# An embedding-and-MLP kernel: a fourth PSUM bank for x, compares split by chunk, the dense load moved, the third transposes split

### What does this kernel compute?

```python
e = jnp.stack([tbl_0[ids[:, 0]], tbl_1[ids[:, 1]],
...
combined = jnp.concatenate([sparse_x, dense_x[:, None, :]], axis=1)
interact = jnp.einsum('bfd,bgd->bfg', combined, combined)
return interact[:, _TRIU_I, _TRIU_J]
...
h = jnp.concatenate([z, r_dense_x], axis=1)
h = jnp.maximum(h @ W_top1 + b_top1, 0.0)     # 479 x 512
h = jnp.maximum(h @ W_top2 + b_top2, 0.0)     # 512 x 256
y = h @ W_top3                                # 256 x 1
```

### What does the change do?

The row numbers, until now copied to a PSUM bank of their own (`row_ps`), stay in SBUF. The bank becomes the fourth of `x_ps`. A piece of a one-hot matrix, until now one VectorE operation over up to four chunks with two tensor inputs, is made by one operation for each chunk, with the row numbers of the chunk as one value per partition. The load of the second block's dense features moves from behind all the weight loads into the fourth slot of their sequence, and the later weight loads move back by one slot. The third transposes of a tail, which turn two blocks of `z` in one step with a wait between them, become two steps.

```diff
--- before.py
+++ after.py
@@ -110,8 +110,9 @@
     layer = {kind: [(part, "hi", k) for k in range(n) for part in ("hi", "lo")]
              + [("hi", "lo", k) for k in range(n)] for kind, n in (("h1", n_kz), ("h2", m1))}
     layer["h1"].insert(0, ("w", "x", 0))
-    parts = {"cols": 1, "zt": 1, "h1": -(-len(layer["h1"]) // 2), "h2": -(-len(layer["h2"]) // 2), "y": 1}
-    tail_steps = [(key, part) for key in tail for part in range(parts[key[0]])]
+    parts = {(kind, j): len(z_blocks[j]) if kind == "zt" else -(-len(layer[kind]) // 2) if kind in layer else 1
+             for kind, j in tail}
+    tail_steps = [(key, part) for key in tail for part in range(parts[key])]
 
 
     gathers = [(t, f) for t in range(tiles) for f in range(gathered[t])]
@@ -210,7 +211,7 @@
         at = COVER_START
         span = [at]
         for key, part in tail_steps[:-1]:
-            stage_ends = part == parts[key[0]] - 1 and key[1] == tail_count[key[0]] - 1
+            stage_ends = part == parts[key] - 1 and key[1] == tail_count[key[0]] - 1
             at += COVER_STAGE if stage_ends else COVER[key[0]]
             span.append(at)
         n = tail_to[h] - tail_from[h]
@@ -305,8 +306,7 @@
         round_at = [("hot", item_start[nh + 2 + n]) for n in range(n_kz)] + second
         split_at = [("gram", n_gram + 1 + 2 * n) for n in range(n_kz)] + second
 
-        x_ps = [psum(f"x_ps{b}", [P, BANK]) for b in range(3)]
-        row_ps = psum("row_ps", [P, BANK])
+        x_ps = [psum(f"x_ps{b}", [P, BANK]) for b in range(4)]
         gram_ps = [psum(f"gram_ps{b}", [P, BANK]) for b in range(2)]
         tail_ps = [psum(f"tail_ps{b}", [P, BANK]) for b in range(2)]
 
@@ -331,7 +331,6 @@
         hot_rounded = sem("hot_rounded")
         hot_split = sem("hot_split")
         xt_cleared = sem("xt_cleared")
-        row_no_ready = sem("row_no_ready")
         piece_ready = sem("piece_ready")
         piece_used = sem("piece_used")
         turn_full = [sem(f"turn_full{k}") for k in range(RAW)]
@@ -350,11 +349,9 @@
         last_y_full = sem("last_y_full")
 
 
-        last_h1 = [ps[:, 0:BLOCK] for ps in x_ps + [row_ps]]
+        last_h1 = [ps[:, 0:BLOCK] for ps in x_ps]
         last_h2 = [tail_ps[m][:, 0:BLOCK] for m in range(m2)]
         last_y = gram_ps[0][0:1, 0:BLOCK]
-
-        row_no = {n: row_ps[:, sum(row_kinds[:i]):sum(row_kinds[:i + 1])] for i, n in enumerate(row_kinds)}
 
         def columns(p):
 
@@ -522,8 +519,8 @@
 
 
             ids_at = {int((IDS * (n - IDS_FROM) * per_item) // BURST): n for n in range((nh + 1) // IDS + 1, ids_loads)}
-            weights_at_burst = [k for k in range(WEIGHTS_FROM, len(gathers) // BURST) if k not in ids_at][:n_loads // 2]
-            dense_at = min(k for k in range(WEIGHTS_FROM, max(ids_at)) if k not in ids_at and k not in weights_at_burst)
+            weights_at_burst = [k for k in range(WEIGHTS_FROM, len(gathers) // BURST) if k not in ids_at][:n_loads // 2 + 1]
+            dense_at = weights_at_burst.pop(n_kz)
             for k in range(max(ids_at) + 1):
                 if k in ids_at or k in weights_at_burst or k == dense_at:
                     burst_landed(sp, k)
@@ -633,15 +630,16 @@
                         last = nc.tensor.transpose(ps[:, c * P:(c + 1) * P],
                                                    gram[:, q:q + 2, :].rearrange("p q g -> p (q g)"), ident[:, :])
                 elif kind == "zt":
-                    for n, (odd, of) in enumerate(z_blocks[j]):
-                        if n > 0:
-                            last.then_inc(rest_turned, 1)
-                            pe.wait_ge(rest_turned, h + 1)
-                        rows = slice(odd * groups_block, (odd + 1) * groups_block)
-                        for s in range(QUAD):
-                            last = nc.tensor.transpose(
-                                ps[0:of.stop - of.start, s * groups_block:(s + 1) * groups_block],
-                                z[rows, s, of], ident[rows, rows])
+                    odd, of = z_blocks[j][part]
+                    if part > 0:
+                        pe.wait_ge(rest_turned, h + 1)
+                    rows = slice(odd * groups_block, (odd + 1) * groups_block)
+                    for s in range(QUAD):
+                        last = nc.tensor.transpose(
+                            ps[0:of.stop - of.start, s * groups_block:(s + 1) * groups_block],
+                            z[rows, s, of], ident[rows, rows])
+                    if part < parts[key] - 1:
+                        last.then_inc(rest_turned, 1)
                 elif kind in layer:
                     products_of = layer[kind]
                     w = slice(j * P, (j + 1) * P)
@@ -668,7 +666,7 @@
                         pe.wait_ge(tail_copied[h2_bank], h * tail_per[h2_bank] + tail_nth["h2", c] + 1)
                         last = nc.tensor.matmul(ps[0:1, 0:BLOCK], w3_sb[:, c:c + 1], h2[:, c, :],
                                                 start=(c == 0), stop=(c == m2 - 1))
-                if part == parts[kind] - 1:
+                if part == parts[key] - 1:
                     last.then_inc(tail_full[kind], 1)
 
             pe.wait_ge(ident_ready, 1)
@@ -728,9 +726,10 @@
             tail_step(h, ("zt", 0), 0)
             tail_step(h, ("zt", 1), 0)
             last_start(3)
+            tail_step(h, ("zt", 2), 0)
             for m in range(m1):
                 last_h1_with_hi(m, 0)
-            tail_step(h, ("zt", 2), 0)
+            tail_step(h, ("zt", 2), 1)
             for k in range(n_kz - 1):
                 for m in range(m1):
                     last_h1_with_lo(m, k)
@@ -799,7 +798,7 @@
                     copy(xt[:, b:b + P, fs[0]:fs[-1] + 1], src).then_inc(x_copied, 1)
                 elif kind == "tail":
                     h, key, part = what
-                    if part == parts[key[0]] - 1:
+                    if part == parts[key] - 1:
                         tail_copy(act, h, key)
                 elif kind == "gram":
                     gram_copy(act, copy, gram_copied, (0, 1) if what[0] >= shared_from else range(QUAD), *what)
@@ -848,22 +847,19 @@
                     else:
                         dve.wait_ge(ids_wide_in[it // IDS % IDS_RING], (it // IDS // IDS_RING + 1) * 16)
                 reach(dve, piece_used, p + 1 - RING)
-                n = b - a
-                nc.vector.tensor_tensor(columns(p), ids_wide[:, it // IDS % IDS_RING, it % IDS, 0:width].unsqueeze(1).to_broadcast([P, n, width]),
-                                        row_no[chunks[j]][:, a:b].unsqueeze(2).to_broadcast([P, n, width]),
-                                        ALU.is_equal).then_inc(piece_ready, 1)
+                for c in range(a, b):
+                    last = nc.vector.tensor_scalar(columns(p)[:, c - a, :], ids_wide[:, it // IDS % IDS_RING, it % IDS, 0:width],
+                                                   row_sb[chunks[j]][:, c:c + 1], None, ALU.is_equal)
+                last.then_inc(piece_ready, 1)
                 if p == item_start[it] and it == first_item[j] and j not in direct:
                     hot_residue(j)
 
             dve.wait_ge(consts_ready, 1 + len(row_kinds))
-            for n in row_kinds:
-                copy(row_no[n], row_sb[n][:, :]).then_inc(row_no_ready, 1)
-            dve.wait_ge(row_no_ready, len(row_kinds))
             nc.vector.memset(xt[:, :, feats:], 0.0).then_inc(xt_cleared, 1)
             for (kind, *what), made in zip(order, pieces_made()):
                 if kind == "tail":
                     h, key, part = what
-                    if part == parts[key[0]] - 1:
+                    if part == parts[key] - 1:
                         tail_split(dve, h, key)
                 elif kind == "gram":
                     if what[0] < DIRECT:
```

### What did one profiled run look like?

The page is one execution under the profiler, slowest core; times in us unless marked ns, Lnnn a source line. Parts: engine busy times, 40 slices in busy tenths (PEclk is TensorE's granted clock), DMA queues, the critical chain, the costliest instruction groups (busy, mean ns, idle before and its releaser), DMA issues.

```text
span 460.3 us, 8754 instructions
## 1 busy us (share of the span) xinstructions
PE 426.3 (93%) x3364; PEld 401.8 (87%) x3364; DVE 232.0 (50%) x264; ACT 271.1 (59%) x932; POOL 260.0 (56%) x276
## 2 busy tenths in 40 slices
PE   4989993699999999999999999999999999889597
PEld 3769993689999999999999999999999999889496
DVE  4879894154365534681465535681456424311042
ACT  3445750576667674747667674757566566766242
POOL 5555756565655556566656666666656665665200
PEclk9999997699999999999999999999999999999799
DMA  6775233121222122221222122222221221111000
GB/s 177 223 222 138 83 109 94 53 68 42 58 64 63 41 55 67 64 68 43 57 63 60 50 58 64 64 58 54 57 63 43 68 59 35 42 47 40 25 0 2
DMA packets 17850, 31.56 MB, mean 69 GB/s; under 512 B 5704, under 2 KB 8656, under 8 KB 17808
## 3 DMA queue, kind: packets, MB, share of 16 engines
q0 software_dynamic: 8576, 17.58, 15.0%
q1 hardware_dynamic: 8352, 12.62, 9.2%
q10 hardware_dynamic: 880, 0.80, 0.6%
HBM read 30.96 MB, written 0.01 MB: 67 GB/s over the span
## 4 chain that ended last, share of the span: by engine, by line
DMA 53%; issue 21%; POOL 19%; PE 5%; POOLq 0%; ACT 0%
DMA raw<-in_tbl,ids_sb 52%; POOL raw L557 19%; PE gram_ps L609 2%; DMA ids_sb<-in_ids 0%; PE x_ps L700 0%; POOLq L383 0%; PE tail_ps L711 0%; PE tail_ps L633 0%; PE tail_ps L642 0%; PE x_ps L694 0%; PE x_ps L695 0%; PE x_ps L704 0%; PE x_ps L574 0%; PE gram_ps L752 0%; PE tail_ps L717 0%
## 5 line engine op out<-in xcount | busy, mean ns | idle before, releaser
L557 POOL DMA_INDIRECT raw<-in_tbl,ids_sb x268 | 259.1, 967 | 169.8 <-DMA raw<-in_tbl,ids_sb 113.7
L852 DVE TENSOR_TENSOR onehot<-ids_wide,row_ps 128x1024 fp32r<-128x1024 int16 (+1 forms) x166 | 186.5, 1159 | 94.7 <-PE x_ps L593 93.8
L593 PE MATMUL x_ps<-onehot,hot_hi 128*128 128x256 f32 x586 | 152.7, 296 | 4.0 <-issue 2.0
L394 ACT COPY gram<-gram_ps 32x104 f32<-32x104 f32 x496 | 117.6, 237 | 59.5 <-PE gram_ps L609 51.7
L609 PE MATMUL gram_ps<-xt 128*128 128x108 f32 x1024 | 132.5, 281 | 13.6 <-ACT gram L394 12.0
L593 PE MATMUL x_ps<-onehot,hot_lo 128*128 128x256 f32 x586 | 144.9, 281 | 0.0
L609 PEld LDWEIGHTS gram_ps<-xt 128*128 128x128 f32 x1024 | 124.8, 196 | 16.5 <-ACT gram L394 12.9
L593 PEld LDWEIGHTS x_ps<-onehot,hot_hi 128*128 128x128 f32 x586 | 110.8, 189 | 10.5 <-ACT xt L371 4.6
L593 PEld LDWEIGHTS x_ps<-onehot,hot_lo 128*128 128x128 f32 x586 | 111.0, 189 | 0.0
L371 ACT COPY xt<-x_ps 128x128 f32<-128x128 f32 (+1 forms) x100 | 45.9, 514 | 37.4 <-PE x_ps L593 36.6
L799 ACT COPY xt<-x_ps 128x512 f32<-128x512 f32 (+1 forms) x72 | 41.7, 628 | 6.8 <-PE x_ps L574 6.8
(11 more groups left out here) (76 smaller groups left out, 321.6 us busy)
## 6 DMA issues: line engine op xcount, KB each, us to landing
ids_wide<-in_hot_ids SPq DMA_DIRECT2D x18, 256.0 KB, 3.4
raw<-in_tbl,ids_sb POOLq DMA_INDIRECT x268, 2.5
hot_in<-in_tbl SPq DMA_DIRECT2D x14, 256.0 KB, 3.4
hot_in<-in_tbl SPq DMA_DIRECT2D x6, 320.0 KB, 3.7
weights_in_place<-in_w SPq DMA_DIRECT2D x10, 128.0 KB, 2.2
dense_sb<-in_dense_t ACTq DMA_DIRECT2D x6, 128.0 KB, 2.3
dense_sb<-in_dense_t SPq DMA_DIRECT2D x2, 128.0 KB, 3.0
w1d_sb<-in_w SPq DMA_DIRECT2D x2, 128.0 KB, 2.2
```

The source lines that it names most:

```text
L394: last = copy(gram[rows, :, per_fill * i:per_fill * (i + 1)], src)
L557: nc.gpsimd.indirect_dma_start(out=raw[k][:, f, :], out_offset=None, in_=sources[f], in_offset=bass.IndirectOffsetOnAxis(ap=ids_sb[:, t, f ...
L593: last = nc.tensor.matmul(ps, table[:, chunk_at[j] + c, :], moving[:, c - a, :], start=(c == 0 and table is tables_of[0]), stop=(c == chun ...
L852: nc.vector.tensor_tensor(columns(p), ids_wide[:, it // IDS % IDS_RING, it % IDS, 0:width].unsqueeze(1).to_broadcast([P, n, width]), row_n ...
```

### How long did it take before?

| what | value |
|---|---|
| median of three runs | 461.89 us |
| the profiled execution's own time, and its span | 462.05 us, 460.3 us |
| TensorE busy | 426.3 us (93%) |
| VectorE, ScalarE, GpSimd busy | 232.0, 271.1, 260.0 us |
| compares, 1024 columns / 768 columns | 130 of 1217 ns, 36 of 950 ns |
| matmuls with a one-hot chunk: hot_hi, hot_in | 586 and 84 (one chunk each) |
| median gather on GpSimd | 947 ns |
| hot item of TensorE behind the ScalarE copy to xt, in all | 1.7 us |
| granted TensorE clock, mean; from 430 to 445 us | 0.978; 0.77 |

### What was expected?

The prediction took GpSimd's chain of gathers, then 28 us of work in series, to set the end. Without contention 461.9 + 0.7 gave about 462 to 463 us; +6 for slower gathers made 468 us, range 459 to 482.

### Faster or slower?

The kernel now needs 1.4% more time.

Timed side by side in ten runs each, the kernel after took 470.17 us (median), the kernel before 463.36 us. The ratio is 1.0136 (95% interval 1.0084 to 1.0188): slower by 1.4%. The profiled execution of the kernel after took 467.94 us, with a span of 465.8 us.

What follows compares the result with a forecast made beforehand.

Steps and rivals of the forecast that it cites:

- The gather stream, not TensorE, sets the end: Whole kernel: GpSimd's gathers set the end though TensorE is 93% busy; about 0 of the sooner dense load reaches it.
- The fourth bank is worth nothing: Copies of xt before hot items: it removes at most the 1.7 us TensorE waits there, off the end.
- The compare takes something from GpSimd: New one-hot compares wholly in SBUF slow GpSimd's gathers: +5 to +18 us, taken as +6, slightly likelier than not.
- the place where the delay falls: Gathers on the bursts' chain, some 178: each loses an estimated 0.03 to 0.1 us.
- the cause itself: Old compares read row numbers from PSUM and leave gathers at 947 ns; new ones, wholly in SBUF, may delay them.
- A lower clock after a longer idle stretch, +1 us: Behind a longer idle stretch before 432, the granted clock may stay lower: an estimated +1 us.
- The number of compares: One-hot compares on VectorE: about 670 of 256 columns instead of 166 of up to 1024.
- Third transposes in two steps, 0.3 us: Last block: turning the third transposes in two steps saves about 0.3 us.

### Why was the prediction right, and where its steps missed?

**The main cause.** The kernel got slower because its new one-hot compare, made as one small `tensor_scalar` on VectorE for each chunk with the row number read from SBUF, delays GpSimd's gathers, which are held until a compare under way has ended, and the chain of gathers sets the end. With that compare alone changed the kernel took 466.37 us, 1.0144 (1.0089 to 1.0198) of before; the whole change measured 470.17 us against 463.36, 1.0136 (1.0084 to 1.0188). With everything of the change but the compare and the fourth bank it took 459.52 us, 0.9953 (0.9903 to 1.0004). The step from the compare to the end is visible in the profiles: GpSimd's busy time grew from 259.1 to 267.8 us with its waits unchanged, and the last gather started at 437.00 instead of 429.60.

**The gather stream, not TensorE, sets the end: right.** TensorE was 93% busy, but the last turn waited 4.19 us for a gather and no gather waited for another engine. The dense load alone, moved ahead, took away an 11.9 us stall of TensorE and left the time at 461.39 us, 1.0025 (0.9981 to 1.0069). The stall was passed on: TensorE's waits for gathers rose from 5.6 to 14.2 us there, and to 17.5 us in the whole change.

**The fourth bank is worth nothing: right, as far as intervals of 0.5% to either side can tell.** The changed kernel with three banks instead of four measured 1.0130 (1.0073 to 1.0187), against 1.0136 with four. TensorE had waited 1.7 us in all for copies ahead of hot items, off the end.

**The compare takes something from GpSimd: right in direction, and 6 us of forecast against 7.4 us by which the last gather was late; but two steps of it failed.** The forecast was 468 us, 6 over the kernel before; the medians lie 6.8 us apart. That the sum came close is partly luck: it added 6 us for the gathers, 1 us for the clock and took off 0.3, 6.7 in all; the profiles have 7.4 us later gathers and 1.9 us won back behind them, 5.5 in all.

The first is the place where the delay falls. The forecast spread 0.03 to 0.1 us evenly over 178 gathers on the chain. The mean of all gathers did rise by 32 ns (967 to 999). But it lies in few: over all, gathers took 9.1 us more above 0.95 us each (14.6 against 5.5), and 7.2 of those 9.1 us fall ahead of 62 us. There VectorE runs compares back to back and among them the residues `hot_lo` (the low parts of the tables), which have two SBUF inputs. One gather, begun under the last compare of a train, took 5.79 us, until four residues behind it had ended; before, gathers slipped in between those residues and took 1.97 us. It came back (5.73 us) in the run with the compare alone changed. It isn't needed for the loss, though: with the change on three banks the longest gather took 2.57 us, and the last one still started at 436.17. After 73 us the stream lost only 1.8 us more (5.6 to 7.4).

The second is the cause itself. The forecast gave all of it to compares that lie wholly in SBUF, as against old ones that read the row numbers from PSUM. That is one half: two kernels equal but for the place of the row number took 466.98 us (SBUF) and 461.52 us (PSUM). As a second tensor input to the old single compare for up to four chunks, row numbers in SBUF cost 7.7% (1.0678 to 1.0864). The other half is the form of the compare, `tensor_scalar` on one chunk in place of `tensor_tensor` on four: with the row number left in PSUM it measured 1.0080 (1.0041 to 1.0119), and with a constant, so that no row number was read, 1.0110 (1.0024 to 1.0195). There 55 of 98 gathers that began under a compare took over 0.97 us, where 0.95 is usual, and none of 115 in the kernel before. In the profile with the new form and the row number in PSUM the last gather is not late (428.45 against 429.60), so how the form costs time there stays open.

The traces show how the form delays a gather. The late ones are held to the end of a compare: each of the 55 ended 0.81 to 0.83 us behind one, as did all 82 late ones behind compares with two SBUF inputs. And the new compares don't run one column at a time. An old compare takes 267 ns for 256 columns (1217 ns for 1024, 950 ns for 768), and old ones in a train follow each other every 1131 ns, so each has about 64 ns on top. A new one against a constant starts 202 ns behind the one in front of it; one column at a time would be 267 + 64 = 331 ns, two at a time an estimated 134 + 64 = 198 ns. With a row number it is 263 (SBUF) or 267 ns (PSUM), some 60 ns more. Whether size matters beside this no run shows, and neither why with the row number in SBUF a gather can be held through a whole train (one took 2.88 us), while with it in PSUM none under a compare took over 1.2 us, and against the constant one did (1.93 us).

The Trainium skill, in "SBUF — State Buffer", section "Who interferes with whom", says that a VectorE instruction with two SBUF inputs contends with a GpSimd instruction that reads SBUF, and one with at most one SBUF input outside the two-port modes does not. The traces agree: with the row numbers as a second SBUF input 82 of 101 gathers that began under a compare were late, with 46.0 us in all over the usual 0.945, and under the old compare with one SBUF input none of 115.

In the same section the skill says that `tensor_scalar` can enter a mode that uses both ports and then contends with GpSimd, and that whichever starts first keeps the shared ports for its whole instruction. The traces agree with this for the new compares: their pace is that of two columns at a time, and the late gathers were held to a compare's end. It also fits that some gathers get through: against the constant, 53 of the 55 late ones began 0.17 to 0.30 us ahead of the end of the compare under way, while of 42 that began 0.32 us or more ahead of it only two were late.

**A lower clock after a longer idle stretch, +1 us: wrong.** The forecast saw TensorE's new idle time in one piece in front of the last turn. It came in pieces instead, of 4.67 and 4.83 us in front of turns at 404.37 and 410.29, and the clock was at its lower level (1.2 of 2.4 GHz) from 402.0 to 415.7 us, where before it was there from 430.6 to 437.5, around the last turn. The granted clock over these stretches of the kernel before:

```profile
430.00:434.00 4.00, 1.09 (x4) 0.72 (x4) 0.00 (x0) 0.71 (x1) 0.54 (x1) 0.58 0.08 23
434.00:439.00 5.00, 4.97 (x29) 4.97 (x30) 1.44 (x6) 1.31 (x6) 0.00 (x0) 0.65 0.00 0
```

and of the kernel after (the third last number is the granted clock in both; the others are the length and the busy time of TensorE, its weight loads, VectorE, ScalarE and GpSimd):

```profile
400.00:430.00 30.00, 19.98 (x137) 18.57 (x138) 1.70 (x4) 12.86 (x52) 18.70 (x20) 0.77 0.17 42
430.00:450.00 20.00, 17.80 (x145) 16.36 (x144) 5.62 (x19) 10.84 (x34) 4.87 (x6) 1.00 0.08 21
```

Full speed was back by 430, and from the last gather to the end the kernel after needs 28.8 us instead of 30.7: 1.9 us of the 7.4 come back. The ten profiles, with those of the experiments, fall into the same two groups: in three the clock didn't fall behind the last gather and the end took 28.7 to 28.8 us, in the other seven it fell and the end took 30.2 to 31.3. The span grew by 5.5 us (460.3 to 465.8), which is 7.4 less 1.9.

**The number of compares: misread.** The forecast counted 670 from the matmul records, 586 and 84; the profile after has 628. The 84 records with unsplit tables are two for each of 42 chunks (586 + 42 = 628). The forecast was 42 too high, which changed nothing in the sum.

**Third transposes in two steps, 0.3 us:** too small to settle; the run with them and the dense load measured 0.9953 (0.9903 to 1.0004), with the load alone 1.0025 (0.9981 to 1.0069).

### What carries over to other kernels?

Where gathers issued by GpSimd form the chain that sets the end, a change to VectorE is priced by what it does to the gathers, not by its own duration: sort the gathers by the VectorE operation that they begin under, and look at the long ones one by one. A second operand moved from PSUM to SBUF, or a `tensor_tensor` exchanged for `tensor_scalar` operations that run two columns at a time, can cost more than a freed PSUM bank gives: a faster VectorE operation can be the worse neighbour. And a stall of an engine that is not last in the chain, here 11.9 us, can be removed without a microsecond coming out: look whether the engine waits at a later point for the stream that is.

### What did the runs show of the hardware?

- A gather that began under a compare with two SBUF inputs waited for the end of the operation under way (up to 1.97 us instead of 0.95), and ended 0.81 to 0.83 us behind it. In a train of residues that followed a compare, one waited for the whole train (5.79 us, and 5.73 us with the compare alone changed).
- A `tensor_scalar` compare of 256 int16 columns into fp32r, SBUF to SBUF, starts 202 ns behind the one in front of it against a constant, under the 267 ns that 256 columns take in a `tensor_tensor` compare. One value per partition, in SBUF or in PSUM, costs about 60 ns more (263 and 267 ns; 344 and 350 ns in duration against 285).
- These compares, with one SBUF tensor input, also hold gathers: 18 to 55 of about a hundred took over 0.97 us, where none did under the single `tensor_tensor` compare with one SBUF input.
